# Normalising attention rows and adding the projection: from VectorE to ScalarE and GpSimd, with the second transposes and the projection one group later

## The edit

For all pairs of groups but those of the last batch, ScalarE copies the transposed rows of y and their sums from PSUM to SBUF (into the space of a weight that is no longer needed), VectorE takes the reciprocals from there, two chunks of scores later than before, and GpSimd multiplies. ScalarE also copies the projection to SBUF, and GpSimd adds it to the residual stream. YT and PROJ stand in the first group of the next batch and no longer in the last group of the pipeline's batch (LATER is QUADS + 1), so that those of batch 2 come after the loop. The last batch's normalisation and projection stay on VectorE. Behind the loop, VectorE's layer norm statistics wait for two batches and not for three, and the third batch's come after the first FFN weights.

```diff
--- before.py
+++ after.py
@@ -130,10 +130,13 @@
         nmax_p = sb("nmax_p", [P, NT, 2, 3, 2], BF16)
         nmaxT = sb("nmaxT", [12, 2, T], BF16)
         yT_raw = sb("yT_raw", [P, T])
-        rden = sb("rden", [P, NT, 8])
+        rden = sb("rden", [P, 2, NT, 8])
         y_all = sb("y_all", [P, NT, C])
 
         yT = sb("yT", [P, T])
+
+        p_out = w1_raw[:, :, :]
+        yq_out = w2_raw[:, 0:NT * 8 * (HD + 1)].rearrange("p (i h d) -> p i h d", i=NT, h=8)
 
 
 
@@ -210,10 +213,12 @@
         y_evac = sem("y_evac")
         yq_done = sem("yq_done")
         rden_ok = sem("rden_ok")
+        yq_ok = sem("yq_ok")
         y_norm = sem("y_norm")
         yT_done = sem("yT_done")
         yT_ok = sem("yT_ok")
         proj_done = sem("proj_done")
+        p_evac = sem("p_evac")
         x2_ok = sem("x2_ok")
         stored = sem("stored")
         held = sem("held")
@@ -289,12 +294,12 @@
 
         EVEN = "S0 S1 V0 S2 S3 V1 M S4 S5 V2 S6 S7 V3 S8 S9 V4"
         ODD = "S0 S1 V0 Y S2 S3 V1 M S4 S5 V2 S6 S7 V3 S8 S9 V4"
-        LAST = "S0 S1 V0 Y S2 S3 V1 M S4 S5 YT V2 S6 S7 PROJ V3 S8 S9 V4"
-        STEPS = [order.split() for order in (EVEN, ODD, EVEN, LAST)]
+        FIRST = "S0 S1 V0 S2 S3 V1 M S4 S5 YT V2 S6 S7 PROJ V3 S8 S9 V4"
+        STEPS = [order.split() for order in (FIRST, ODD, EVEN, ODD)]
 
         V_PARTS = ((0, 0, 256), (0, 256, 512), (1, 128, 512), (2, 256, 512), (3, 384, 512))
 
-        LATER = {"S": 0, "V": 3, "M": 1, "Y": 4, "YT": QUADS, "PROJ": QUADS}
+        LATER = {"S": 0, "V": 3, "M": 1, "Y": 4, "YT": QUADS + 1, "PROJ": QUADS + 1}
 
         def later(what):
             return LATER[what.rstrip("0123456789")]
@@ -322,7 +327,7 @@
             return ring_ps[:, END[j, what] if at_end(b, j, what) else turn(j, what) % BANKS, :]
 
         def proj_bank(b):
-            return ring_bank(b, QUADS - 1, "YT" if isinstance(b, int) else "PROJ")
+            return ring_bank(b, QUADS - 1, "YT" if at_end(b, QUADS - 1, "YT") else "PROJ")
 
         def ring_before(b, j, what):
 
@@ -342,14 +347,13 @@
                 if at:
                     b2, q = at[0], 4 * at[0] + at[1]
                     if was == "Y":
-                        return [(y_norm, pair(*at) + 1)]
+                        return [(yq_ok, pair(*at) + 1)]
                     if was == "M":
                         return [(mT_ok, q + 1)]
                     if was == "YT":
                         return [(yT_ok, b2 + 1)]
                     if was == "PROJ":
-
-                        return [(s_max, S_CHUNKS * (4 * step + QUADS - 1) + before_part(QUADS - 1, was) + 1)]
+                        return [(p_evac, b2 + 1)]
                     return [(s_max, S_CHUNKS * q + int(was[1:]) + 1)]
 
         def split(eng, b, full, parts, rest, done, evac, steps):
@@ -594,15 +598,32 @@
                     pool.affine_select(out=part, in_=part, compare_op=ALU.is_ge, fill=0.0, base=0,
                                        pattern=[[0, 4], [1, P]], channel_multiplier=-1).then_inc(p_masked, 1)
 
+            def normalise(b, j):
+
+                n = pair(b, j)
+                pool.wait_ge(yq_ok, n + 1)
+                pool.wait_ge(rden_ok, n + 1)
+                dst = y_all[:, :, 8 * (j // 2) * HD:8 * (j // 2 + 1) * HD].rearrange("p i (h d) -> p i h d", d=HD)
+                pool.tensor_tensor(dst, yq_out[:, :, :, 0:HD],
+                                   view(rden[:, n % 2, :, :], [[8, NT], [1, 8], [0, HD]]), ALU.mult).then_inc(y_norm, 1)
+
+            def add_x1(b):
+
+                pool.wait_ge(p_evac, b + 1)
+                pool.wait_ge(bproj_added, b + 1)
+                pool.tensor_tensor(tiles(x2_sb, b), p_out, tiles(x1_sb, b), ALU.add).then_inc(x2_ok, 1)
+
             pool.wait_ge(v_ok, B)
             pool.wait_ge(vst_set, 3)
 
             def attention(b, steps=range(QUADS)):
                 for j in steps:
-                    for n, step in ((1, split_max), (2, stage_v), (2, mask_p)):
+                    for n, step in ((1, split_max), (2, stage_v), (2, mask_p), (4, normalise)):
                         at = back(b, j, n)
-                        if at:
+                        if at and (step is not normalise or j % 2 == 1):
                             step(*at)
+                    if j == 0 and back(b, j, 5):
+                        add_x1(back(b, j, 5)[0])
 
 
             split_max(0, 0)
@@ -617,9 +638,13 @@
                     if n < 3:
                         part, step = next(late)
                         part(pool, B - 1, [step])
-                    else:
-                        add_bproj(2 * (n - 3) + half)
+                    elif n == 3 and half == 1:
+                        normalise(*back(b, j, 4))
+                        add_bproj(0)
+                    elif n == 4:
+                        add_bproj(1 + half)
             attention(1, [3])
+            add_bproj(B - 1)
             with pool.Fori(2, B) as b:
                 attention(b)
 
@@ -629,9 +654,11 @@
             rstd_of(ln(2, 1))
             stage_v(B - 1, 2)
             mask_p(B - 1, 2)
+            add_x1(B - 2)
+            stage_v(B - 1, 3)
+            mask_p(B - 1, 3, [0, 1, 2])
             rstd_of(ln(2, 2))
-            stage_v(B - 1, 3)
-            mask_p(B - 1, 3)
+            mask_p(B - 1, 3, [3])
             for b in range(B):
                 if b == B - 1:
                     rstd_of(ln(2, b))
@@ -722,21 +749,45 @@
                 act.wait_ge(pv_done, 4 * b + j + 1)
                 act.activation(yT_raw[:, :], y_ps, ACT.Copy).then_inc(y_evac, 1)
 
+            def yq_rows(b, j):
+
+                n = pair(b, j)
+                act.wait_ge(yq_done, n + 1)
+                if j % 4 == 3:
+
+                    act.wait_ge(y_norm, n)
+                yq = ring_bank(b, j, "Y").rearrange("p (i h d) -> p i h d", i=NT, h=8)
+                act.activation(yq_out, yq[:, :, :, 0:HD + 1], ACT.Copy).then_inc(yq_ok, 1)
+
+            def proj_out(b):
+                act.wait_ge(proj_done, b + 1)
+                need(act, x2_ok, b)
+                act.activation(p_out, ring_bank(b, QUADS - 1, "PROJ").rearrange("p (i c) -> p i c", i=NT), ACT.Copy
+                               ).then_inc(p_evac, 1)
+
             def proj_rows(b):
                 act.wait_ge(yT_done, b + 1)
                 act.activation(yT[:, :], ring_bank(b, QUADS - 1, "YT"), ACT.Copy).then_inc(yT_ok, 1)
 
             def attention(b, steps=range(QUADS)):
                 for j in steps:
-                    for n, step, args in ((2, exps, (range(0, 4),)), (1, max_rows, ()), (2, exps, (range(4, 6),)),
-                                          (QUADS, proj_rows, ()), (2, exps, (range(6, 10),)), (3, y_out, ())):
+                    for n, step, args in ((2, exps, (range(0, 2),)), (QUADS, yq_rows, ()), (2, exps, (range(2, 4),)),
+                                          (1, max_rows, ()), (2, exps, (range(4, 6),)), (QUADS + 1, proj_rows, ()),
+                                          (2, exps, (range(6, 8),)), (QUADS + 1, proj_out, ()), (2, exps, (range(8, 10),)),
+                                          (3, y_out, ())):
                         at = back(b, j, n)
-                        if step is proj_rows:
-                            if at and j == QUADS - 1:
+                        if step is yq_rows:
+                            if at and j % 2 == 1 and not (isinstance(b, int) and b == B):
+                                step(*at)
+                        elif step in (proj_rows, proj_out):
+                            if at and j == 0:
                                 step(at[0])
                         elif at and not (step is y_out and at[1] % 2 == 0):
                             step(*at, *args)
-            over_batches(act, attention)
+            attention(0)
+            attention(1)
+            with act.Fori(2, B) as b:
+                attention(b)
 
 
             attention(B, [0])
@@ -781,6 +832,7 @@
                 if (kind, b) == (2, 0):
 
                     pe.wait_ge(s_max, S_CHUNKS * NQ)
+                    pe.wait_ge(p_evac, B - 1)
                 bank = tq_ps[b] if kind == 1 else t_ps[kind // 2]
                 for i in range(NT):
                     last = pe.transpose(bank[:, i * P:(i + 1) * P], xn[:, b, i, :], ident[:, :])
@@ -944,7 +996,7 @@
             def proj(b):
                 pe.wait_ge(yT_ok, b + 1)
 
-                bank = proj_bank(b) if isinstance(b, int) else take_bank(b, QUADS - 1, "PROJ")
+                bank = proj_bank(b) if at_end(b, QUADS - 1, "YT") else take_bank(b, QUADS - 1, "PROJ")
                 for i in range(NT):
                     last = pe.matmul(bank[:, i * P:(i + 1) * P], yT[:, i * P:(i + 1) * P], wproj[:, :])
                 last.then_inc(proj_done, 1)
@@ -1008,7 +1060,8 @@
             pe.wait_ge(v_ok, B)
             pe.wait_ge(qk_evac, 4 * B)
             attention(0, [2, 3])
-            with pe.Fori(1, B) as b:
+            attention(1)
```

(27 more changed lines are left out.)

## The computation

```python
# x: (4, 512, 128); 16 heads of 8 dimensions
def attn(x, w_attn, b_attn, w_proj, b_proj):
    q, k, v = split(x @ w_attn + b_attn, 3)            # heads(): (B, 16, T, 8)
    a = einsum("bhqd,bhkd->bhqk", q, k) / sqrt(8)
    a = softmax(where(causal, a, -inf))
    y = einsum("bhqk,bhkd->bhqd", a, v)
    return y.transpose(0, 2, 1, 3).reshape(B, T, C) @ w_proj + b_proj
x = x + 0.5 * ffn(layernorm(x))                        # up, gelu, down; weights depend on the batch
x = x + attn(layernorm(x))
x = x + 0.5 * ffn(layernorm(x))
```

## Where the time went without the edit

| | |
|---|---|
| time, median of 3 runs | 233.79 us (233.51 to 234.94) |
| the profiled execution's own time | 234.53 us |
| its span | 232.8 us |
| busy: PE, DVE, ACT, POOL | 203.7, 194.2, 143.3, 106.0 us |
| chain that ended last | PE 57%, DVE 20%, issue 8%, DMA 5%, POOL 4% |

### Its profile

One profiled execution on the slowest core, in us unless ns is written; L12 is line 12 of the kernel. 1 busy time (PEld: TensorE's weight loads), 2 busy tenths in 40 slices (PEclk: granted clock), 3 DMA queues, 4 the chain that ended last, 5 costly groups with the idle time before them and its releaser, 6 DMA issues.

```text
span 232.8 us, 5961 instructions
## 1 busy us (share of the span) xinstructions
PE 203.7 (87%) x1734; PEld 106.4 (46%) x1734; DVE 194.2 (83%) x776; ACT 143.3 (62%) x255; POOL 106.0 (46%) x211
## 2 busy tenths in 40 slices
PE   0597999988956998998899999999998999999993
PEld 0457668465412332433343433434334344479663
DVE  4889969708799989999999999999999998837611
ACT  2262463624136877887769778688887796840540
POOL 3534314102948758777644355246442686403000
PEclk9999999999975579999999999999999999999999
DMA  6653200754344502551211122022200023202411
GB/s 186 165 180 94 93 0 0 244 161 139 131 143 150 185 13 69 178 189 53 71 54 44 43 69 70 2 69 68 70 2 2 1 91 109 79 3 47 137 45 45
DMA packets 21055, 20.33 MB, mean 87 GB/s; under 512 B 2086, under 2 KB 19884, under 8 KB 21036
## 3 DMA queue, kind: packets, MB, share of 16 engines
q1 hardware_dynamic: 20208, 19.57, 26.8%
q10 hardware_dynamic: 828, 0.53, 0.8%
HBM read 12.52 MB, written 7.37 MB: 85 GB/s over the span
## 4 chain that ended last, share of the span: by engine, by line
PE 57%; DVE 20%; issue 8%; DMA 5%; POOL 4%; SPq 2%; ACT 2%; DVEq 0%; POOLq 0%; ACTq 0%
PE PS L924 13%; PE PS L866 11%; DVE PS L1159 10%; PE PS L820 10%; PE PS L798 7%; PE PS L890 6%; DVE nmax L1159 4%; DMA x_sb<-in_L_attn_x 2%; PE PS L949 2%; PE PS L786 2%; PE PS L908 2%; DVE xn L1067 1%; DMA k_rows<-kp 1%; PE PS L845 1%; SPq L416 1%
## 5 line engine op out<-in xcount | busy, mean ns | idle before, releaser
L1159 DVE CUSTOM_DVE_ANT_0 PS<-PS,causal 128x512 f32<-128x512 f32 (+3 forms) x256 | 116.0, 529 | 9.6 <-PE PS L866 9.4
L709 ACT ACTIVATE PT<-PS 128x512 f32<-128x512 f32 x160 | 86.5, 597 | 19.3 <-PE PS L890 18.0
L866 PE MATMUL PS<-kb,qb 48*128 48x512 bf16 (+3 forms) x256 | 56.0, 323 | 6.8 <-DVE nmax L1159 3.9
L594 POOL TENSOR_SCALAR_AFFINE_SELECT PT<-PT 128x512 f32<-128x512 f32 x64 | 39.5, 639 | 44.3 <-ACT PT L709 44.0
L890 PE MATMUL PS<-qb,kb 51*128 51x128 bf16 (+3 forms) x256 | 54.5, 315 | 1.4 <-DMA qb<-nmaxT 1.1
L924 PE MATMUL PS<-PT,v_st 128*32 128x256 f32 (+2 forms) x640 | 51.2, 397 | 2.1 <-ACT yT_raw L723 1.7
L866 PEld LDWEIGHTS PS<-kb,qb 48*128 48x128 bf16 x256 | 18.8, 97 | 44.2 <-DVE nmax L1159 28.1
L1159 DVE DVE_READ_ACCUMULATOR2_ANT nmax<- 128x1 f32 x256 | 36.3, 142 | 0.0
L507 POOL TENSOR_TENSOR rstd<-var_eps,mhalf 128x4 f32<-128x4 f32 x12 | 12.4, 1035 | 46.8 <-DVE var_eps L1057 46.7
L820 PEld LDWEIGHTS PS<-w2e,hT 128*128 128x128 f32 x256 | 30.0, 192 | 2.0 <-issue 1.8
L820 PE MATMUL PS<-w2e,hT 128*128 128x128 f32 x256 | 30.6, 275 | 0.0
(11 more groups left out here) (92 smaller groups left out, 194.7 us busy)
## 6 DMA issues: line engine op xcount, KB each, us to landing
even_bc<-even_rows SPq DMA_DIRECT2D x8, 512.0 KB, 3.6
qb<-q_rows SPq DMA_DIRECT2D x32, 96.0 KB, 2.3
kb<-k_rows SPq DMA_DIRECT2D x32, 96.0 KB, 2.4
q_rows<-qp SPq DMA_DIRECT2D x4, 384.0 KB, 2.6
k_rows<-kp SPq DMA_DIRECT2D x4, 384.0 KB, 3.0
x_sb<-in_L_attn_x SPq DMA_DIRECT2D x4, 256.0 KB, 5.7
q_rows<-qp SPq DMA_DIRECT2D x4, 256.0 KB, 2.9
k_rows<-kp SPq DMA_DIRECT2D x4, 256.0 KB, 3.1
```

The costliest lines, as they stand in the source:

```text
L594: pool.affine_select(out=part, in_=part, compare_op=ALU.is_ge, fill=0.0, base=0, pattern=[[0, 4], [1, P]], channel_multiplier=-1).then_inc ...
L709: act.activation(PT[:, j % 2, c * 512:(c + 1) * 512], e_bank(j, c), ACT.Exp).then_inc(exp_done, 1)
L866: return pe.matmul(dst, rows_of(qb, hh, j, ROWS)[:, i * P:w], rows_of(kb, hh, j, ROWS)[:, 0:w])
L1159: return dve.tensor_tensor_reduce(out=src, in0=src, in1=causal[:, T - src.shape[1]:T], scale=-1.0, scalar=-NEG, op0=ALU.add, op1=ALU.min, ...
```

## Timing with the edit

New time over old: 1.0141, so slower.

| | before | after |
|---|---|---|
| time, median | 233.69 us (233.51 to 234.94) | 237.57 us (235.62 to 238.33) |
| ratio | | 1.0141, 95% interval 1.0078 to 1.0203 |
| the profiled execution's own time | 234.53 us | 235.62 us |
| its span | 232.8 us | 233.6 us |
| busy: PE, DVE, ACT, POOL | 203.7, 194.2, 143.3, 106.0 us | 202.1, 189.8, 146.6, 112.5 us |

The kernel became slower by about 3.9 us, not faster by 1.5. The work moved as meant: VectorE lost 4.4 us of busy time, ScalarE gained 3.3 and GpSimd 6.5. The four executions of the changed kernel lie 2.7 us apart, and the profiled one is the shortest of them. Its mean granted clock of TensorE was 0.962; the others had 0.953, 0.949 and 0.955. So the trace of the changed kernel shows only 0.8 us of span, and the rest has to be looked for in a longer execution.

The account below looks back on a forecast made before the run. The prediction took VectorE to set the attention's pace, with TensorE close behind. Its terms, -4.6 + 1.2 (TensorE's pace) + 0.7 (GpSimd at seams) + 1.2 (ScalarE's copies) = -1.5 us, gave 232.3 us, range 229.9 to 234.9 us.

Parts of the forecast that it names:

- VectorE sets the pace: Attention loop: VectorE busy 14.97 of 15 us, TensorE close behind at 13.91, its waits for ring banks being waits for VectorE.
- 4.6 us less on it: Loop: six multiplies of 0.424 us and three residual additions of 0.686 us leave VectorE; about 1.2 us lost to TensorE's pace.
- evens out TensorE's groups: Attention loop: YT and PROJ leave the group that also holds Y, evening out TensorE's groups; no separate size given.
- 0.7 us for the lot: Seams: GpSimd's multiply and addition between last mask and split delay M, partly hidden by filled banks; 0.7 us in all.
- 1.2 us for ScalarE's copies of YT and PROJ: Behind the loop, where ScalarE is full: batch 2's two copies of 0.598 us add 1.2 us to the end.
- The way to a slower kernel: GpSimd's addition delays M beyond the ring's cover, copies hold up exponentials: loop gains nothing, end loses 1.5 us; 235.3 us.

## Review

### Why the prediction was wrong

The prediction was 232.3 us, 1.5 us faster. Measured were 237.57 us against 233.69, a ratio of 1.0141 (1.0078 to 1.0203). Two things make up the difference: the gain that was forecast did not come, and the change had a cost that was not foreseen. The main cause of the loss is one seam between two groups in GpSimd's program ahead of the loop, where the multiply pushed another addition in front of the split of the maxima: TensorE sat idle for 1.53 us, and in six of eight executions the mean clock was lower; the trace of one of them has TensorE's granted clock at 0.50 for 3.4 us behind that stretch. With that one addition (1.28 us) put in the middle of its group, the kernel took 235.45 us, 2.1 to 2.4 us less. A reciprocal root ahead of the attention's last mask cost 1.1 to 1.2 us more. With the multiplies and the residual additions in the middle of their groups, and the change otherwise as it was, the kernel took 234.35 us, as the kernel before.

- "VectorE sets the pace, and 4.6 us less on it are 3.4 us less of time." **Wrong, and this is the step that failed.** VectorE was busy for 14.97 of 15 us in the window that was read, but no part of a group with YT and PROJ lay in that window. From one M transpose to the next the groups of a batch took 7.2, 9.1, 7.3 and 7.8 us, with VectorE busy for 7.20, 8.57, 7.27 and 7.80 us. The group of 9.1 us is not VectorE's, and just there stood all the additions and every second multiply. With the additions left out altogether the kernel took 234.41 us, ratio 1.0008 (0.9988 to 1.0027), that group stayed at 9.10 us, and VectorE waited 0.56 us for scores where the addition had been. What makes such a group long is YT and PROJ on TensorE: the loop's last group took 8.9 us with them, with or without the addition on VectorE, and 7.2 us once they were gone. That leaves the multiply in the middle of a batch: its group fell from 7.8 to 7.0 us, or to 7.2 with GpSimd's operations in the middle of their groups. In that variant the stretch from the first M transposes to the last row maximum is 2.9 us shorter than before, and 1.75 us of this are YT and PROJ of the third batch, which only went behind the loop. So what the 4.6 us were worth is about 1.2 us, an estimate from these numbers, net of what GpSimd's operations still cost there, and not 3.4. The Trainium skill ("Perfetto Trace Analysis", section "Optimization Strategy") says that a kernel can have regimes in which the most-contended engine differs. The traces agree, down to single groups of 7 to 9 us.
- "YT and PROJ leave the group that also holds Y, which evens out TensorE's groups." **Wrong.** The group with YT and PROJ stayed the long one wherever it stood: 9.1 us before, 9.6 after, and 9.1 with GpSimd's operations in the middle of their groups.
- "GpSimd's operations at the seams cost 0.7 us for the lot." **Too small, and one of them was missed.** With the multiplies and residual additions in the middle of their groups, and the bias's addition where the change had put it, the kernel was 3.2 to 3.5 us faster than as changed, the effect on the clock included. In the loop that was 0.3 us for each batch (31.2 us against 30.9). What the prediction did not look at is the program ahead of the loop. The diff shows that an addition of the bias had moved from the inside of a group to the last seam, behind the multiply: 0.63 + 1.28 us stand between masks and split there, and the wait is 1.53 us.
- The clock, of which the prediction said nothing. **Missed.** Nothing in the profile before points to it: there TensorE has no such idle stretch, and the clock is at 1.00 from 86 us to the end. In the changed kernel two executions of eight took 235.3 and 235.6 us at a mean clock of 0.962 or 0.963, and six took 237.0 to 238.3 us at 0.949 to 0.955. The trace of a long one shows the clock falling to 0.50 at about 122.0 us, 0.3 us after the end of the idle stretch of 1.5 us, and rising at about 125.4 us; TensorE did 14 matmuls in 2 us instead of 24, and the group took 10.8 us instead of 9.3. Its span was 2.2 us longer than the short one's, of which that group is 1.5 us. Most of the rest, 0.6 us, lies in a group some 30 us earlier, which started under the first stretch at 0.50, the one that both kernels have, and saw the clock rise later. With the bias's addition moved, or with the multiplies and additions moved, no execution of ten had a mean clock under 0.96. The Trainium skill ("TensorE: Matmul & The Clock Gate", section "What's actually happening") has two levels for this clock, 1.2 and 2.4 GHz, set by how busy TensorE has been lately. The rows agree, with 0.50 and 1.00 and the idle stretch ahead of the fall.
- "Behind the loop, 1.2 us for ScalarE's copies of YT and PROJ." **The net number came out by luck; the cause was another.** From the last row maximum to the end of the span it is 49.15 us before and 52.1 after, 2.9 us more, and the loop's last group is 1.75 us shorter in return (8.9 to 7.2 us), which leaves 1.2 us. Of the 2.9 us, 1.1 us is a reciprocal root that the change put ahead of the attention's last mask; with the mask first it was 50.9 us. The remaining 1.8 us are those from the last maximum to the last exponential (11.8 us before, 13.6 after), and they stay without ScalarE's copy of the projection. TensorE's own YT and PROJ, busy for 0.66 and 1.16 us, add up to that; that they are the cause is argued from these numbers and was not tried by itself. If so, the move of YT and PROJ by itself is about even.
- The way to a slower kernel that the prediction gave, 235.3 us, was GpSimd's addition delaying M and ScalarE's copies holding up the exponentials. **Near in its number for the two short executions, 235.3 and 235.6 us, and in part right.** The loop gained nothing, as it said, up to its last group: from the first group's M transposes to the fifteenth's it is 108.1 us before and 108.3 after. But the longest delay of M came from the bias's addition and not from the projection's, and the end's loss was not ScalarE's copy of the projection.

The sum for an execution without the second stretch at the lower clock: from the first M transposes to the loop's last maximum 1.5 us less, of which 1.75 are YT and PROJ of the third batch, and 0.4 a group in which the first stretch at 0.50 ended earlier than in the trace before; behind it 2.9 us more; ahead of the first M transposes 0.6 us less. That is the 0.8 us between the two spans. The mean of the six long executions is 237.9 us, 2.4 us above the mean of the two short ones.

What stays open: why the clock falls after that stretch in some executions and not in others that wait just as long. Most of the 0.6 us ahead of the first M transposes is chance, as they stand anywhere from 67.1 to 67.8 us in the traces of the other variants, and at 68.0 in the trace before. What was not tried is both repairs together, GpSimd's operations in the middle of their groups and the last mask ahead of the reciprocal root. If their gains add up, the kernel takes about 233.2 us (234.35 less 1.1 to 1.2), an estimate, which would be some 1 us faster than the kernel before.

### What to carry to other kernels

Cut the profile at the pipeline's own seams, not into even windows, and ask for each group which engine is never idle in it: work taken off the busiest engine counts only in the groups that this engine sets. When GpSimd gets work in a pipeline, put it where GpSimd waits anyway, between two masks here, and not ahead of the short operations that another engine's next step hangs on; and follow what the new work pushes aside. An idle stretch of TensorE can cost the clock on top of its own length: here the 1.5 us of idling, against 0.4, cost 0.8 us by themselves and 2.4 us in an execution whose clock fell. Executions of one kernel that lie 2 us apart, with different mean clocks, are the sign of it.

### What the runs showed of the hardware

In the trace of the changed kernel's long execution, a single idle stretch of 1.5 us of TensorE, among groups in which it was busy for over 80% of the time, was followed by 3.4 us at a granted clock of 0.50, and the group around them took 1.5 us longer. Six of the eight executions of that kernel had the lower mean clock that goes with it. With the stretch at 0.94 us or at 0.39 us, no execution of the changed variants showed a mean clock under 0.96; of the kernel before, which has no such stretch in its trace, one execution of 38 had 0.955 (234.97 us), and what happened in it was not traced. Where the stretch was there, a reordering at the end of the kernel left the two sorts of executions as they were, 233.8 to 234.7 us at 0.963 and 235.9 to 237.1 us at 0.956. The trace of a long one has the same picture: 1.53 us of idling until 121.2 us, and mean granted clocks of 0.55 from 121 to 123 us and 0.59 from 123 to 125.
